# A graph layer's node rows for nine of 202 edge groups computed by matrix products instead of indirect gathers

## The edit

Groups 14, 27, 40, ... 118 are not gathered. The node rows, cut into three bf16 parts that add up to the f32 value, are kept in SBUF, in columns of `A` that no group has reached yet. For each such group the 512 source indices are loaded on all partitions; VectorE makes 25 masks of 128 x 512 (index minus partition number equal to 128 times the block), five a step; TensorE multiplies them with the table's 25 blocks, one tile of the group a step, and VectorE adds the three parts. The one-hots of the sources' low bits are made on VectorE too. GpSimd leaves these groups out.

```diff
@@ gnn_kernel
+    DRAWN = list(range(14, 127, 13))
+    TILE_JOBS = [(g - 5 + k, -1, g, k, 0, 0) for g in DRAWN for k in range(TILES)]
+    NEAR = sorted(NEAR + TILE_JOBS, key=lambda x: x[0])
+    LAST_JOB = {g: NEAR.index((g - 5 + TILES - 1, -1, g, TILES - 1, 0, 0)) for g in DRAWN}
+    MASKS_EACH = 5
...
+        def table_part(k, upper):
+            n = BLKS - XB
+            b0, b1 = (n, BLKS) if upper else (0, n)
+            return A[:, XB:XB + b1 - b0, XC[upper] + k * D:XC[upper] + (k + 1) * D], xt_sb[:, b0:b1, :]
...
@@ SyncE, step
+                    for n in drawn_at(g + 10):
+                        wait_from(sp, node_found, n)
+                        sp.dma_start(drawn_src, src_rows[DRAWN[n]:DRAWN[n] + 1, :].rearrange("a (x y) -> a x y", x=EARLY_BLKS).to_broadcast(
+                            [P, EARLY_BLKS, GROUP // EARLY_BLKS])).then_inc(src_row_loaded, 16)
...
@@ GpSimd
+            def gather_if(g, j, turn):
+                if drawn_at(g):
+                    pool.sem_inc(slot_turns, 1)
+                else:
+                    gather(g, j, turn)
...
@@ ScalarE, start
+            for upper in range(2):
+                to, rows = table_part(0, upper)
+                nc.scalar.copy(to, rows).then_inc(table_cut, 1)
+            act.wait_ge(table_rest, 2)
+            for upper in range(2):
+                to, rows = table_part(1, upper)
+                nc.scalar.copy(to, rows).then_inc(table_mid, 1)
...
@@ TensorE
                 for k in range(TILES):
-                    mm = nc.tensor.matmul(ps_a, xg[:, j, k, D:ROW].bitcast(BF16), oh_key[:, sl, k, :], start=(k == 0), stop=(k == TILES - 1))
+                    hot = drawn_hot[:, k, :] if drawn_at(g) else xg[:, j, k, D:ROW].bitcast(BF16)
+                    mm = nc.tensor.matmul(ps_a, hot, oh_key[:, sl, k, :], start=(k == 0), stop=(k == TILES - 1))
...
+            def draw(c):
+                _, _, g, k, _, _ = NEAR[c]
+                pe.wait_ge(masks_done, DRAWN.index(g) + 1)
+                pe.wait_ge(table_parts, 1)
+                wait_from(pe, near_used, c - 1)
+                for hb in range(BLKS):
+                    mm = nc.tensor.matmul(ps[:, 5 + c % 2, 0:PARTS * D], mask_of(hb)[:, k * P:(k + 1) * P], table_rows(hb),
+                                          start=(hb == 0), stop=(hb == BLKS - 1))
+                mm.then_inc(near_done, 1)
...
@@ VectorE, start (and once more for the third part)
+            for upper in range(2):
+                cut, rows = table_part(0, upper)
+                nc.vector.tensor_tensor(rows, rows, cut, ALU.subtract).then_inc(table_rest, 1)
...
@@ VectorE, loop
+            def masks(n, h0, h1):
+                dve.wait_ge(node_found, n + 1)
+                if n:
+                    dve.wait_ge(near_done, LAST_JOB[DRAWN[n - 1]] + 1)
+                for hb in range(h0, h1):
+                    ins = nc.vector.tensor_scalar(mask_of(hb).rearrange("p (a e) -> p a e", a=2), node_of, float(P * hb), None, ALU.is_equal)
+                if h1 == BLKS:
+                    ins.then_inc(masks_done, 1)
...
@@ VectorE, step: behind messages(g) and one_hots(g + 1), ahead of add_windows(g)
+                        for n in drawn_at(g + 9):
+                            find_nodes(n)
+                        for m in range(MASKS_EACH):
+                            for n in drawn_at(g + 9 - m):
+                                masks(n, m * MASKS_EACH, (m + 1) * MASKS_EACH)
+                        for n in drawn_at(g + 2):
+                            find_low(n)
+                        for n in drawn_at(g + 1):
+                            low_hots(n)
```

More of the change, by code:

```diff
@@ L10 @@
 I32 = mybir.dt.int32
+I16 = mybir.dt.int16
 ALU = mybir.AluOpType
@@ L37, in wait_from, with gnn_kernel @@
         eng.wait_ge(sem, count)
-def gnn_kernel(nc, n_edges, x_nat, x_t, src_cols, dst_rows, dst_cols, ea_t, W1n_two, W2n_b1n, b2n, W1e, b1e, W2e, b2e,
+def gnn_kernel(nc, n_edges, x_nat, x_t, src_cols, src_rows, dst_rows, dst_cols, ea_t, W1n_two, W2n_b1n, b2n, W1e, b1e, W2e, b2e,
                res_w, dp_scale, gamma, beta, W1_t, b1, out):
@@ L76, in gnn_kernel @@
         NEAR += [(READY[n] + STAGES + c // each, n, d0, d1, h0, b0 + nb) for c, (d0, d1, h0) in enumerate(spans)]
+    DRAWN = list(range(14, 127, 13))
[3 more added lines that the diff above has]
+    MASKS_EACH = 5
+    XB, XC, XR = 8, (AC - PARTS * D, AC - 2 * PARTS * D), AC - 2 * PARTS * D
+    MC0 = XR - GROUP
+    XG0 = AC - 2 * 2 * D
     assert max(x[0] for x in NEAR) <= GROUPS - 2 and sorted(x[0] for x in NEAR) == [x[0] for x in NEAR]
@@ L91, in gnn_kernel @@
         busy |= {x[0], x[0] + 1}
+    for g in DRAWN:
+        busy |= set(range(g - 10, g + 1))
     UNROLLED = {g // RING for g in busy}
@@ L185, in gnn_kernel @@
         early.close()
+        EARLY_BLKS = 8
         A = sb("A", [P, BLKS, AC], BF16)
-        EARLY_BLKS = 8
+        drawn = A[:, 0:TILES, XG0:AC].bitcast(F32)
+        drawn_hot = A[:, 0:TILES, XG0 + 2 * D:AC]
+        drawn_src = A[:, 0:EARLY_BLKS, XR:XG0].bitcast(I32)
+        drawn_lo = A[:, 0, XR:XR + 2 * TILES].bitcast(I32)
+        node_of = A[:, TILES:TILES + 2, XG0:AC].bitcast(I16)
+        drawn_lof = cols[:, 11:11 + TILES]
+        part_col = cols[:, 15:16]
         assert 4 * (HALF_COLS + NP + BLKS * D + 2 * SLOTS * GROUP + 2 * GROUPS * TILES + 3 * GROUPS + H + D + 14 * D + 64 + 2 * NCLEAR) <= EARLY_BLKS * AC * 2
@@ L294, in gnn_kernel @@
         root_added = sem("root_added")
+        src_row_loaded = sem("src_row_loaded")
+        node_found = sem("node_found")
+        masks_done = sem("masks_done")
+        hot_done = sem("hot_done")
+        table_cut = sem("table_cut")
+        table_rest = sem("table_rest")
+        table_mid = sem("table_mid")
+        table_parts = sem("table_parts")
+        low_found = sem("low_found")
         near_done = sem("near_done")
@@ L308, in row, with table_rows, mask_of, drawn_at @@
             return ap.rearrange("p (a d) -> p a d", a=1).to_broadcast([P, nb, D])
+        def table_part(k, upper):
+            n = BLKS - XB
+            b0, b1 = (n, BLKS) if upper else (0, n)
+            return A[:, XB:XB + b1 - b0, XC[upper] + k * D:XC[upper] + (k + 1) * D], xt_sb[:, b0:b1, :]
+        def table_rows(hb):
+            n = BLKS - XB
+            return A[:, XB + hb % n, XC[hb // n]:XC[hb // n] + PARTS * D]
+        def mask_of(hb):
+            return A[:, hb, MC0:MC0 + GROUP]
+        def drawn_at(g):
+            return [n for n, x in enumerate(DRAWN) if isinstance(g, int) and x == g]
         def a_cols(b0, b1, c0, c1):
@@ L324, in steps, with rows_landed, walk @@
                 step(g, g % RING, g // RING)
-        def walk(eng, step):
-            i = 0
+        place = [0]
+        def rows_landed(j, turn, tiles):
+            drawn_there = len([x for x in DRAWN if x % RING == j and x // RING < place[0]])
+            return 16 * TILES * turn + 16 * tiles - 16 * TILES * drawn_there
+        def walk(eng, step, i=0, unrolled=UNROLLED):
             while i < up(GROUPS, RING):
-                if i in UNROLLED:
+                place[0] = i
+                if i in unrolled:
                     for g in range(RING * i, min(RING * (i + 1), GROUPS)):
@@ L334, in walk @@
                 else:
-                    end = min(k for k in UNROLLED if k > i)
+                    end = min(k for k in unrolled if k > i)
                     with eng.Fori(i, end) as t:
@@ L339, in walk @@
                     i = end
+            place[0] = 0
         def stage_of(g, k):
@@ L443, in load_ahead @@
                     sp.dma_start(ea[:, j, :], ea_t[:, bass.ds((g + RING) * P, P)]).then_inc(ea_landed[j], 16)
-                    sp.wait_ge(gathered[j], 16 * TILES * turn + 16 * TILES)
+                    if drawn_at(g):
+                        sp.wait_ge(low_found, drawn_at(g)[0] + 1)
+                    else:
+                        sp.wait_ge(gathered[j], rows_landed(j, turn, TILES))
                     sp.dma_start(idx[:, j, :], src_cols[:, bass.ds((g + RING) * TILES, TILES)]).then_inc(idx_landed[j], 16)
@@ L493, in _ @@
                            allow_small_or_imprecise_dtypes=True).then_inc(iotas, 1)
+            nc.gpsimd.iota(part_col, pattern=[[0, 1]], base=0, channel_multiplier=1, allow_small_or_imprecise_dtypes=True).then_inc(iotas, 1)
             nc.gpsimd.memset(ident[:, :], 0.0).then_inc(idents, 1)
@@ L514, in gather @@
                 gather_group(xt_table, idx, xg, gathered, g, j)
-            steps(pool, gather)
+            def gather_if(g, j, turn):
+                if drawn_at(g):
+                    pool.sem_inc(slot_turns, 1)
+                else:
+                    gather(g, j, turn)
+            COMMON = 2
+            for g in range(COMMON * RING):
+                gather(g, g % RING, g // RING)
             pool.wait_ge(flag_made, 1)
             fast = nc.gpsimd.value_load(flags[0:1, 0:1], min_val=0, max_val=1)
-            with pool.If(fast == 0):
```

(66 more changed lines are left out.)

## The program it belongs to

```python
x_t = mlp2(x, W1n, b1n, W2n, b2n)            # node rows, 3125 x 64
e_t = mlp2(edge_attr, W1e, b1e, W2e, b2e)    # edge rows, 103125 x 64
msgs = x_t[src] * e_t * dp_scale
aggregated = segment_sum(msgs, dst, num_segments=3125)
x = layernorm(x + layernorm(x + aggregated * res_w) * gamma + beta)
# second layer: a mean of x[src] by dst, then one linear layer and a layernorm
msum = segment_sum(x[src], dst); deg = segment_sum(ones, dst)
out = layernorm(x + (concat([x, msum / max(deg, 1)]) @ W.T + b))
```

## The kernel as it stood

| | |
|---|---|
| median of 3 executions | 1067.11 us (1065.95 to 1072.03) |
| the profiled execution, its own time | 1069.67 us |
| its span in the profile | 1067.8 us |
| busy: TensorE / VectorE / ScalarE / GpSimd | 832.3 / 586.8 / 249.9 / 768.2 us |
| mean granted TensorE clock | 0.883 of full speed |
| chain that ended last | PE 46%, DMA 22%, issue 11%, POOL 9%, DVE 7%, ACT 4% |
| largest link of the chain | DMA xg<-xt_table,idx, 20% |
| first and last gather start | 28.5 us, 1035.1 us |

### One profiled run, no edit

One profiled execution on the slowest core, in us unless ns is written; L12 is line 12 of the kernel. 1 busy time (PEld: TensorE's weight loads), 2 busy tenths in 40 slices (PEclk: granted clock), 3 DMA queues, 4 the chain that ended last, 5 costly groups with the idle time before them and its releaser, 6 DMA issues.

```text
span 1067.8 us, 21837 instructions
## 1 busy us (share of the span) xinstructions
PE 832.3 (78%) x7097; PEld 639.6 (60%) x7097; DVE 586.8 (55%) x1947; ACT 249.9 (23%) x753; POOL 768.2 (72%) x817
## 2 busy tenths in 40 slices
PE   7587877778777777887778977868887688877896
PEld 5465655556555555665556755656775566655675
DVE  3665455565445565545465555466555655556665
ACT  2121212222222222221223221222221221222213
POOL 2777777777777777777777777777777777777760
PEclk6699788988888889979888899798899899998998
DMA  5322222222222222222222222222222222222221
GB/s 156 71 70 66 70 66 65 75 65 66 70 65 66 75 66 67 69 65 70 66 70 67 69 66 70 66 72 69 66 68 70 67 68 68 67 71 68 69 52 35
DMA packets 100256, 73.87 MB, mean 69 GB/s; under 512 B 60389, under 2 KB 86629, under 8 KB 100149
## 3 DMA queue, kind: packets, MB, share of 16 engines
q0 software_dynamic: 25792, 52.87, 19.1%
q1 hardware_dynamic: 70869, 18.31, 7.8%
q10 hardware_dynamic: 3488, 1.31, 0.5%
HBM read 69.97 MB, written 2.44 MB: 68 GB/s over the span
## 4 chain that ended last, share of the span: by engine, by line
PE 46%; DMA 22%; issue 11%; POOL 9%; DVE 7%; ACT 4%; DVEq 0%; POOLq 0%; SPq 0%; ACTq 0%
DMA xg<-xt_table,idx 20%; PE ps L765 16%; PE ps L754 11%; PE ps L772 9%; POOL xg L484 9%; PE ps L742 5%; DVE msg L1018 3%; ACT hT L577 3%; PE ps L816 2%; PE ps L718 1%; DVE oh_key L1028 1%; DMA xT<-x_t 1%; DMA idx<-src_cols 1%; ACT fin_sq L594 1%; PE ps L750 1%
## 5 line engine op out<-in xcount | busy, mean ns | idle before, releaser
L484 POOL DMA_INDIRECT xg<-xt_table,idx x806 | 762.2, 946 | 267.0 <-issue 229.2
L754 PE MATMUL ps<-w2e_bd,hT 128*128 128x128 f32 x1616 | 256.7, 307 | 93.0 <-ACT hT L577 92.7
L754 PEld LDWEIGHTS ps<-w2e_bd,hT 128*128 128x128 f32 x1616 | 215.7, 208 | 131.8 <-ACT hT L577 125.9
L576 ACT ACTIVATE hT<-ps,cols 128x256 f32<-128x256 f32 x202 | 95.8, 474 | 767.6 <-PE ps L742 676.6
L1028 DVE TENSOR_SCALAR oh_key<-iota_k,keyf 128x500 bf16<-128x500 f16 x808 | 241.3, 360 | 1.8 <-ACT keyf L560 1.6
L765 PE MATMUL ps<-oh_key,xg 128*128 128x500 bf16 x808 | 239.5, 425 | 1.0 <-DVE A L1043 1.0
L1018 DVE TENSOR_TENSOR msg<-ps,xg 128x256 f32<-128x256 f32 x202 | 85.5, 423 | 278.7 <-DMA xg<-xt_table,idx 245.8
L772 PE MATMUL ps<-oh_rel,msg 128*65 128x20 f32 x1616 | 141.0, 224 | 91.3 <-DVE msg L1018 90.8
L772 PEld LDWEIGHTS ps<-oh_rel,msg 128*65 128x65 f32 x1616 | 131.1, 154 | 113.7 <-DVE msg L1018 113.2
L1043 DVE TENSOR_TENSOR A<-ps,A 128x500 f32 x202 | 137.2, 679 | 108.2 <-PE ps L765 106.5
L742 PEld LDWEIGHTS ps<-ea,w1e_bd 128*128 128x128 f32 x808 | 140.8, 219 | 43.3 <-issue 18.7
(11 more groups left out here) (93 smaller groups left out, 207.2 us busy)
## 6 DMA issues: line engine op xcount, KB each, us to landing
ea<-ea_t SPq DMA_DIRECT2D x202, 64.0 KB
xg<-xt_table,idx POOLq DMA_INDIRECT x806
idx<-src_cols SPq DMA_DIRECT2D x202, 2.0 KB
xt_table<-ident_h ACTq DMA_DIRECT2D x1, 800.0 KB, 11.7
xt_table<-xt_sb SPq DMA_DIRECT2D x6, 128.0 KB, 1.9
out<-acc SPq DMA_DIRECT2D x5, 128.0 KB
xT<-x_t SPq DMA_DIRECT2D x1, 576.0 KB, 7.1
xb<-x_nat SPq DMA_DIRECT2D x4, 128.0 KB
```

What stands on the lines that cost most here:

```text
L484: nc.gpsimd.indirect_dma_start(out=rows[:, j, k, :], out_offset=None, in_=table[:, :], in_offset=bass.IndirectOffsetOnAxis(ap=index[:, j, ...
L576: nc.scalar.activation(hT[:, s, 0, :, :], z, ACT.Relu, bias=b1e_up[:, 0:1], scale=1.0 - SLOPE)
L754: mm = nc.tensor.matmul(ps_e[sl][:, a * P:(a + 1) * P], hT[:, sl, part, a, :], w2e_bd[:, :], start=False, stop=(a == 1 and part == 1))
```

## Measured

New time over old: 0.9679, so faster.

| | before | after |
|---|---|---|
| median | 1068.7 us (4 runs, 1065.95 to 1072.03) | 1031.18 us (4 runs, 1029.5 to 1036.07) |
| ratio | | 0.9679, 95% interval 0.9647 to 0.9712 |
| profiled execution, its own time | 1069.67 us | 1031.21 us |
| span | 1067.8 us | 1029.2 us |
| busy TensorE / VectorE / GpSimd | 832.3 / 586.8 / 768.2 us | 837.8 / 662.5 / 747.7 us |

The kernel is 3.2% faster. The two profiled spans differ by 38.6 us. The last line says that only 31.5 us of that came from the stretch of the gathers; 7.4 us came ahead of the first one and -0.3 us behind the last.

What follows compares the result with a forecast made beforehand. The prediction took GpSimd's gathers to bound the main loop. From 1067.1 us it took 44.8 us for 36 gathers left out, giving 1022.3 us, and added some 3 us for TensorE stalls: 1025 us, range 1019 to 1042.

Steps and rivals of the forecast that it cites:

- That the gathers bound the loop: Main loop: GpSimd's gathers, 1.244 us a tile, set the pace at 4.98 us a group, against 3.82 us for TensorE and VectorE.
- That TensorE's added products fit: TensorE, main loop: added products take 9.7 us a left-out group; thirteen groups need 59.4 us against 59.8 us of gathers.
- That the masks fit on VectorE's own time: VectorE, main loop: 25 masks cost at most 9 us a left-out group, 1.8 us a step beside 2.8, below 4.98.
- the fear that they would run at twice the one-hots' time: VectorE, main loop: slow masks need 6.4 us in five steps of thirteen; about 1076 us; slower by over 0.5%: 0.07.
- I add some 3 us for stalls where TensorE lags: Main loop: some 3 us added to the 1022.3 us sum for stalls where TensorE falls behind.
- The cut of the table at the start-up: Start-up: copies and subtractions, 3 to 4 us on each engine, lie mostly in waits and may cost 1 us.
- The prediction's 42 us: Whole kernel: the saving forecast, from 1067.1 us before the change to the predicted 1025 us.

## Review

### Why the prediction was right, and which step of it was not

The prediction was 1025 us with 1019 to 1042 as range; measured were 1031.18 us against 1068.7 (ratio 0.9679, 0.9647 to 0.9712). The main cause is the one it named: GpSimd's queue of indirect gathers sets the loop's length, and 36 of its 806 gathers, at 1.25 us each (946 ns of work, 0.30 us between), are gone, 45.0 us. Of these 13.4 us were given back, since the 770 gathers that are left grew from 946 to 963 ns.

**That the gathers bound the loop** held. In the changed kernel too GpSimd was never idle for more than 0.31 us between two gathers. With the 36 gathers put back beside everything that was added, the kernel took 1077.27 us, and the stretch from the first gather to the last grew from 976.1 to 1016.2 us.

**That TensorE's added products fit** held. They were sized at 2.4 us a tile and measured 80.5 / 36 = 2.24 us. A step with a tile's 25 products took 5.09 us, a little over the 5.0 us of its four gathers, and the steps of 3.82 us behind a group that is not gathered made it up. TensorE was granted 0.97 of its clock between 100 and 600 us instead of 0.86, and 0.947 over the whole kernel, where the kernel with one product a tile in the place of 25 had 0.902. By the Trainium skill, page "TensorE: Matmul & The Clock Gate", part 1, the clock is raised for an engine kept at work; these granted clocks agree. With one product a tile the median was 1033.04 us, no better, and the stretch from first to last gather 972.3 us, so the products cost some 3.8 us in this way at most, as far as one profile of each can tell.

**That the masks fit on VectorE's own time** held: sized at no more than 9 us a drawn group, they measured 54.6 / 9 = 6.1 us, and the fear that they would run at twice the one-hots' time did not come true (305 ns against 360).

**"I add some 3 us for stalls where TensorE lags"** is the step that failed, in kind and in size. No gather stalled on TensorE, for none waited for a slot. The loss was in the gathers themselves, which the sum priced at 946 ns in both kernels. Their mean became 963 ns, with single ones of up to 2.77 us, and 17.5 ns x 770 = 13.4 us of the 45.0 were given back. The prediction looked at what the masks cost VectorE and not at what VectorE's operations do to GpSimd.

What lengthened them, by the runs. The stretch from first to last gather was 976.1 us in the change. With 200 of the 225 masks left out and all else kept it was 969.9 us (mean gather 955 ns). With these masks replaced by reductions that keep VectorE just as busy (355.07 us of 500, against 348.63 in the change) it was 967.0 us (951 ns). So it matters which operation VectorE runs, and not only that it is busy: the masks cost some 6 to 9 us. The cut of the table at the start-up, subtractions with two inputs in SBUF, which the prediction priced at 1 us, cost 2 to 3 us more: a gather beside them took 2.33 us, and with the cut left out (and one product a tile) none there took over 1.10. With masks, products and cut all but gone, the stretch was 966.7 us, 4 us above 770 x 1.25 = 962.6.

The trace of the changed kernel shows the same without the runs: of the 13.4 us some 7 lie in gathers beside a mask, 2 at the start-up, 2 in other single gathers, and the rest in the 3 ns by which the middle gather grew. Where a mask was in progress 0.1 us behind a gather's start, 36 of 43 gathers took over 0.97 us; where a one-hot was, 14 of 183; where VectorE was idle, none of 258. And all ten gathers over 1.2 us ended 0.82 or 0.12 us behind the end of such a VectorE operation, as if held until it was through.

The Trainium skill names the mechanism, page "SBUF — State Buffer", section "Who interferes with whom": VectorE and GpSimd share one pair of SBUF ports, held for a whole instruction, and a GpSimd that can't get it cannot write the descriptors of its DMAs. The masks and the reductions agree, and so do the ends of the long gathers; that it is these ports is the page's word, which no run here tests. On operations like the subtractions the section says that one with two inputs in SBUF contends with a GpSimd instruction that reads SBUF, and also that a probe saw none of them stall a DMA; here the gather beside them took 2.33 us, and the measurement decides.

The one-hots are a warning: 808 of them, also from two-byte data in SBUF to two-byte data in SBUF, ran in the kernel before with no gather beside them over 1.05 us. In the changed kernel, with as many, two gathers without a mask or a subtraction beside them took 1.70 and 1.36 us, and two took 1.31 and 1.37 us in the kernel without 200 of the masks. So the effect is not foretold by counting such operations: it goes also by when they fall on a gather, and the change can shift that.

**What stays open.** Most runs of five masks cost one gather 0.08 us, four of the 45 cost 0.7 to 1.8. How long a held gather gets is read off the trace (until VectorE is through, and 0.82 or 0.12 us more), but why most are let through and a few are held to the end is not known. Nor is why the middle gather took 947 ns in the changed kernel and in the one with masks, products and cut all but gone, and 944 or 945 in the six others. One profile was taken of each kernel, and single long gathers move the stretch by 2 us, so the shares are given as ranges.

**The measured gain is partly luck of the start-up.** The spans of the profiled executions differ by 38.6 us, but 7.4 us of it lie ahead of the first gather, where the same 50 products took 421 ns each before and 275 after, at a granted clock of 0.50 and of 1.00. Executions of the unchanged kernel split by as much, 1060.3 to 1063.1 and 1067.8 to 1071.5 us, though none of them was profiled. How much of the medians' difference is this luck is not known. Without it the change is worth what the stretch of the gathers says: 1007.6 - 976.1 = 31.5 us, or 45.0 - 13.4. The prediction's 42 us was too much by 10 on that measure. The time would then have been some 1036 us, still in its range, but 11 us from its 1025 and not 6.

### What to carry to other kernels

Where GpSimd's DMA issues bound a loop, work moved onto VectorE need not be free even when VectorE has time: look at the mean and the longest duration of the issues, not only at the idle time between them. Price the work that is to replace them once for its own engine and once for what it does to GpSimd, and prefer operations that leave GpSimd alone, as the reductions here. Operations that ran beside the issues unharmed can start to hold them when the new work shifts them, as a few one-hots did. And when two medians are compared, look at when the loop began in each profile, for a start-up at another clock can be worth a fifth of the gain.

### What the runs showed of the hardware

- An indirect gather issued by GpSimd takes 940 to 947 ns when undisturbed and took 2.33 us beside two two-input subtractions of 1088 and 512 elements on VectorE, and up to 2.77 us beside 512-element masks. Reductions of 500 elements (0.66 us each) beside it left it at 0.94 us.
- In the eight profiles 35 gathers took over 1.2 us, and each ended 0.81 to 0.83 or 0.12 us behind the end of a VectorE operation on SBUF.
- Five masks of 512 elements from int16 to bf16 ran in 1.08 us together. The one subtraction of the partition number from 512 int32 indices took 0.47 to 0.54 us.
- TensorE's granted clock in the first 28 us is one thing in some executions and another in others: the 50 products of the node rows took 421 ns or 275 ns each, and the loop began at 27.4 to 28.5 or at 21.0 to 21.3 us. TensorE had the same work up to there in each of them.
- With 80 us more of products to do, TensorE's total busy time rose by 5.5 us, while its granted clock rose from 0.883 to 0.947 on average.
